# One-hot tables of a graph network kernel: a DRAM layout in four parts, moved for two steps by one DMA

## The edit

The three tables get a leading dimension of four, each part of 32 rows of partitions and one row that is never used, so that the parts don't join to one dimension of 128. One DMA now moves two steps, and so do the loads of `ids` and `dst` in gcn0, whose DRAM layout is as before. The rings of four one-step buffers become two buffers of two steps, with one semaphore each. A load waits until the second step of the pair before last has been used, and a store waits for the second step of its pair. The gathers, the arithmetic and the loads of edge attributes and runs are unchanged.

```diff
+QUARTERS = 4
-        m.edge_hots = dram("edge_hots", [P, STEPS, BATCH * P], BF16)
-        m.dst_hots = dram("dst_hots", [P, STEPS, BATCH * P], BF16)
-        m.next_rows = dram("next_rows", [P, STEPS, BATCH * DIM])
+        m.edge_hots = dram("edge_hots", [QUARTERS, P // QUARTERS + 1, STEPS, BATCH * P], BF16)
+        m.dst_hots = dram("dst_hots", [QUARTERS, P // QUARTERS + 1, STEPS, BATCH * P], BF16)
+        m.next_rows = dram("next_rows", [QUARTERS, P // QUARTERS + 1, STEPS, BATCH * DIM])
...
+        self.pair, self.half = self.q // TWO, self.r % TWO
...
+    def two_tiles(self):
+        return ds(self.total(BATCH, 0), TWO * BATCH)
+
+    def two_steps(self):
+        return ds(self.total(1, -self.half), TWO)
...
+def quarters(table, n):
+
+    return table[:, 0:P // QUARTERS, n.two_steps(), :]
...
+def halves(pairs, width):
+
+    return [t[:, h * width:(h + 1) * width] for t in pairs for h in range(TWO)]
+
+
+def first_of_two(part):
+
+    return lambda n: None if n.half else part(n)
+
+
+def second_of_two(part):
+
+    return lambda n: part(n) if n.half else None
...
 class Hot:
-        self.half = ring_sb(st, "hot_half", RING, [P, BATCH, P], BF16)
+        self.pairs = ring_sb(st, "hot_half", TWO, [P, TWO * BATCH, P], BF16)
+        self.half = halves(self.pairs, BATCH)
-        self.hot_in = ring_sem(st, "hot_in", RING)
+        self.hot_in = ring_sem(st, "hot_in", TWO)
...
-            sp.wait_ge(self.widened, n.total(1, 1))
-            sp.dma_start(self.half[q][:, :, :].rearrange("p b e -> p (b e)").unsqueeze(1), self.m.edge_hots[:, n.step(), :])\
-              .then_inc(self.hot_in[q], 16)
-        return part
+            sp.wait_ge(self.widened, n.total(1, TWO))
+            sp.dma_start(self.pairs[n.pair][:, :, :].rearrange("p b e -> p (b e)").unsqueeze(1), quarters(self.m.edge_hots, n))\
+              .then_inc(self.hot_in[n.pair], 16)
+        return first_of_two(part)
...
 compgcn_pass, gcn0:
-                    sp.wait_ge(rel_hot, n.total(1, 1))
-                    sp.dma_start(ids[q][:, :], m.rel_rows[n.tiles(), :].rearrange("g e -> (g e)")
-                                 .partition_broadcast(HALF_REL)).then_inc(rel_in[q], 16)
+                    sp.wait_ge(rel_hot, n.total(1, TWO))
+                    sp.dma_start(id_pairs[n.pair][:, :], m.rel_rows[n.two_tiles(), :].rearrange("g e -> (g e)")
+                                 .partition_broadcast(HALF_REL)).then_inc(rel_in[n.pair], 16)
...
                     sp.wait_ge(hot_made, n.total(1, 1))
-                    sp.dma_start(m.edge_hots[:, n.step(), :], half[n.q][:, :, :].rearrange("p b e -> p (b e)").unsqueeze(1))\
-                      .then_inc(hot_out[n.q], 16)
+                    sp.dma_start(quarters(m.edge_hots, n), half_pairs[n.pair][:, :, :].rearrange("p b e -> p (b e)").unsqueeze(1))\
+                      .then_inc(hot_out[n.pair], 16)
                     sp.wait_ge(dst_hot, n.total(1, 1))
-                    sp.dma_start(m.dst_hots[:, n.step(), :], dhot[q][:, :].unsqueeze(1)).then_inc(dhot_out[q], 16)
+                    sp.dma_start(quarters(m.dst_hots, n), dhot_pairs[n.pair][:, :].unsqueeze(1)).then_inc(dhot_out[n.pair], 16)
                     sp.wait_ge(taken, n.total(1, 1))
-                    sp.dma_start(m.next_rows[:, n.step(), :], coming[q][:, :, :].rearrange("p b d -> p (b d)").unsqueeze(1))\
-                      .then_inc(next_out[q], 16)
+                    sp.dma_start(quarters(m.next_rows, n), coming_pairs[n.pair][:, :, :].rearrange("p b d -> p (b d)").unsqueeze(1))\
+                      .then_inc(next_out[n.pair], 16)
...
-                    pipeline(sp, (0, load_ids), (0, load_dst), (3, store_hots))
+                    pipeline(sp, (0, first_of_two(load_ids)), (0, first_of_two(load_dst)), (3, second_of_two(store_hots)))
...
 gat_pass (load_dhot and load_hots; attention_pass and gcn1 alike):
-                    sp.wait_ge(dst_rows, n.total(1, 1))
-                    sp.dma_start(dhot[q][:, :].unsqueeze(1), m.dst_hots[:, n.step(), :]).then_inc(dhot_in[q], 16)
+                    sp.wait_ge(dst_rows, n.total(1, TWO))
+                    sp.dma_start(dhot_pairs[n.pair][:, :].unsqueeze(1), quarters(m.dst_hots, n)).then_inc(dhot_in[n.pair], 16)
...
-                pipeline(sp, (0, load_hots), (0, load_runs), (0, load_dhot))
+                pipeline(sp, (0, first_of_two(load_hots)), (0, load_runs), (0, first_of_two(load_dhot)))
```

More of the change, by code:

```diff
@@ L656, in tiles @@
         return ds(self.total(BATCH, 0), BATCH)
-    def step(self):
-        return ds(self.total(1, 0), 1)
+    def two_tiles(self):
+        return ds(self.total(BATCH, 0), TWO * BATCH)
+    def two_steps(self):
+        return ds(self.total(1, -self.half), TWO)
 def pipeline(eng, *parts):
@@ L785, in part @@
             q = n.q
-            act.wait_ge(self.hot_in[q], n.count(16, 16))
+            act.wait_ge(self.hot_in[n.pair], n.count(16, 16))
             wait_past(act, summed, n.before(sums, 0, self.ring - 1))
-            act.activation(self.full[n.of(self.ring)][:, :, :], self.half[q][:, :, :], ACT.Copy).then_inc(self.widened, 1)
+            act.activation(self.full[n.of(self.ring)][:, :, :], self.half[q], ACT.Copy).then_inc(self.widened, 1)
         return part
@@ L828, in compgcn_pass @@
         g = Gather(nc, m, st, table, DIM)
-        rel_in = ring_sem(st, "rel_in", RING)
+        rel_in = ring_sem(st, "rel_in", TWO)
         comp_made, msg_made = st.sem("comp"), st.sem("msg")
@@ L835, in compgcn_pass @@
             rel_loaded, rel_hot, rel_rows = st.sem("rel_loaded"), st.sem("rel_hot"), st.sem("rel_rows")
-            taken, next_out = st.sem("taken"), ring_sem(st, "next_out", RING)
+            taken, next_out = st.sem("taken"), ring_sem(st, "next_out", TWO)
             rel = st.sb("rel", [HALF_REL, 2 * DIM])
-            ids, rhot = ring_sb(st, "ids", RING, [HALF_REL, BATCH * P]), st.pair_sb("rhot", [HALF_REL, BATCH * P])
-            coming = ring_sb(st, "coming", RING, [P, BATCH, DIM])
+            id_pairs, rhot = ring_sb(st, "ids", TWO, [HALF_REL, TWO * BATCH * P]), st.pair_sb("rhot", [HALF_REL, BATCH * P])
+            coming_pairs = ring_sb(st, "coming", TWO, [P, TWO * BATCH, DIM])
+            ids, coming = halves(id_pairs, BATCH * P), halves(coming_pairs, BATCH)
             rel_ps = [m.ps[2 * q:2 * q + 2] for q in range(TWO)]
@@ L843, in compgcn_pass @@
             iota_put, negated, hot_made, hot_wide = st.sem("iota_put"), st.sem("negated"), st.sem("hot_made"), st.sem("hot_wide")
-            dst_in, dst_far, dst_hot = ring_sem(st, "dst_in", RING), st.sem("dst_far"), st.sem("dst_hot")
-            hot_out, dhot_out = ring_sem(st, "hot_out", RING), ring_sem(st, "dhot_out", RING)
+            dst_in, dst_far, dst_hot = ring_sem(st, "dst_in", TWO), st.sem("dst_far"), st.sem("dst_hot")
+            hot_out, dhot_out = ring_sem(st, "hot_out", TWO), ring_sem(st, "dhot_out", TWO)
             minus_row = st.sb("minus_row", [P, 1])
-            half, wide = ring_sb(st, "hot_half", RING, [P, BATCH, P], BF16), ring_sb(st, "hot", TWO, [P, BATCH, P])
-            dst, dhot = ring_sb(st, "dst", RING, [P, BATCH * P]), ring_sb(st, "dhot", RING, [P, BATCH * P], BF16)
-        else:
-            coming = ring_sb(st, "coming", RING, [P, BATCH, DIM])
+            half_pairs, wide = ring_sb(st, "hot_half", TWO, [P, TWO * BATCH, P], BF16), ring_sb(st, "hot", TWO, [P, BATCH, P])
+            dst_pairs, dhot_pairs = ring_sb(st, "dst", TWO, [P, TWO * BATCH * P]), ring_sb(st, "dhot", TWO, [P, TWO * BATCH * P], BF16)
+            half, dst, dhot = halves(half_pairs, BATCH), halves(dst_pairs, BATCH * P), halves(dhot_pairs, BATCH * P)
+        else:
+            coming_pairs = ring_sb(st, "coming", TWO, [P, TWO * BATCH, DIM])
+            coming = halves(coming_pairs, BATCH)
             hot = Hot(m, st, TWO)
@@ L866, in load_dst @@
                 def load_dst(n):
[L867 to L870, removed]
+                    sp.wait_ge(dst_far, n.total(1, TWO))
+                    sp.dma_start(dst_pairs[n.pair][:, :], m.dst_rows[n.two_tiles(), :].rearrange("g e -> (g e)").partition_broadcast(P))\
+                      .then_inc(dst_in[n.pair], 16)
@@ L886, in load_rows @@
-                    sp.dma_start(coming[q][:, :, :].rearrange("p b d -> p (b d)").unsqueeze(1), m.next_rows[:, n.step(), :])\
-                      .then_inc(rel_in[q], 16)
+                    sp.wait_ge(comp_made, n.total(1, TWO))
+                    sp.dma_start(coming_pairs[n.pair][:, :, :].rearrange("p b d -> p (b d)").unsqueeze(1), quarters(m.next_rows, n))\
+                      .then_inc(rel_in[n.pair], 16)
                 if first:
@@ L891, in _ @@
                         sp.dma_start(rel[:, l * DIM:(l + 1) * DIM], a["L0_gnn_rel_emb"][l, 0:HALF_REL, :]).then_inc(rel_loaded, 16)
-                    pipeline(sp, (0, load_ids), (0, load_dst), (3, store_hots))
-                    for q in range(RING):
```

(52 more changed lines are left out.)

5 lines of the change are left out of this document (removed).

## What the kernel has to compute

```python
for l in range(2):                                    # L0, "gcn0" and "gcn1"
    comp = x[src] * rel_emb[l][ridx]
    agg_f = segment_sum(comp * norm * fmask, dst)
    agg_b = segment_sum(comp * norm * bmask, dst)
    x = relu(agg_f @ w_fwd[l] + agg_b @ w_bwd[l] + x @ w_loop[l])
...
msg += relu(concat(x[src], edge_attr_32) @ w1[l] + b1[l]) @ w2[l] + b2[l]   # L1, "msg": mean by dst
...
for layer in range(3):                                # L2, "gat": widths 256, 256, 128, 8 heads
    e = exp(leaky_relu(al_s[src] + al_d[dst]) - m[dst])
    out = segment_sum(e[:, :, None] * xw[src], dst) / segment_sum(e, dst)
...
score = exp(clip((K[src] * Q[dst] * E).sum(-1) / sqrt(8), -5, 5))           # L3, "att"
wV = segment_sum(V[src] * score, dst)
```

## Where the time went without the edit

| what | value |
|---|---|
| median of 3 runs | 8051.47 us |
| profiled execution | 8048.57 us, span 8046.8 us |
| GpSimd (POOL) busy | 5543.6 us, 69% of the span |
| TensorE (PE) busy | 4738.8 us, 59% |
| VectorE (DVE) busy | 3851.3 us, 48% |
| ScalarE (ACT) busy | 1872.9 us, 23% |
| DMA moved | 1012.26 MB, mean 126 GB/s |
| mean granted TensorE clock | 0.693 |

### Its profile

How to read it: one execution, slowest core, us unless ns; L and a number is a source line. 1 busy time by engine, 2 the same in 40 slices (tenths; PEclk the granted TensorE clock), 3 DMA queues, 4 the chain that set the end, 5 groups by cost and what they waited for, 6 DMA issues and landing times. The chain is left out here.

```text
span 8046.8 us, 125410 instructions
## 1 busy us (share of the span) xinstructions
PE 4738.8 (59%) x34986; PEld 3946.5 (49%) x34987; DVE 3851.3 (48%) x11738; ACT 1872.9 (23%) x4889; POOL 5543.6 (69%) x5840
## 2 busy tenths in 40 slices
PE   2555454333356555557777767777666666566665
PEld 2554453333344444435555545555455555466665
DVE  5444432222232111147777757777566666444444
ACT  1433331111112222222222222222222222111111
POOL 3777766777737777737777557777377777277776
PEclk8777765555557777768887877888755555666666
DMA  4666652222223333335555455555344444245553
GB/s 124 199 190 197 194 146 80 76 78 78 78 60 92 92 93 92 84 100 168 167 169 166 119 154 164 170 167 167 95 116 115 115 115 114 72 131 131 132 132 100
DMA packets 730163, 1012.26 MB, mean 126 GB/s; under 512 B 358264, under 2 KB 399288, under 8 KB 729752
## 3 DMA queue, kind: packets, MB, share of 16 engines
q1 hardware_dynamic: 516328, 550.62, 22.8%
q0 software_dynamic: 213552, 458.86, 22.2%
HBM read 912.10 MB, written 96.87 MB: 125 GB/s over the span
## 5 line engine op out<-in xcount | busy, mean ns | idle before, releaser
L750 POOL DMA_INDIRECT gat_rows<-xw_table,gat_index x2496 | 2360.0, 946 | 1074.3 <-issue 726.3
L1982 PE MATMUL bank<-gat_msg_s,gat_hot 128*128 128x264 f32 (+1 forms) x4992 | 1598.2, 482 | 188.6 <-DVE acc L1904 133.9
L1982 PEld LDWEIGHTS bank<-gat_msg_s,gat_hot 128*128 128x128 f32 x4992 | 1154.8, 272 | 459.7 <-DVE acc L1904 208.7
L799 PE MATMUL bank<-gcn_msg_s,gcn_hot 128*128 128x128 f32 x3328 | 647.3, 375 | 682.7 <-DVE acc L809 659.4
L750 POOL DMA_INDIRECT att_rows<-pre_table,att_index x832 | 785.3, 944 | 377.1 <-issue 243.7
L750 POOL DMA_INDIRECT msg_rows<-pre_table,msg_index x832 | 787.1, 946 | 350.7 <-issue 251.7
L750 POOL DMA_INDIRECT gcn_rows<-in_x,gcn_index x832 | 808.5, 972 | 299.0 <-issue 249.0
L750 POOL DMA_INDIRECT gcn_rows<-x_table,gcn_index x832 | 794.7, 955 | 310.6 <-issue 253.2
L799 PEld LDWEIGHTS bank<-gcn_msg_s,gcn_hot 128*128 128x128 f32 x3328 | 616.4, 286 | 710.9 <-DVE acc L809 573.7
L1883 DVE TENSOR_TENSOR gat_msg_s<-gat_rows,bank 128x2112 f32<-128x2112 f32 (+1 forms) x312 | 622.8, 1996 | 6.8 <-ACT bank L1792 0.6
L990 PE MATMUL bank<-gcn_rel,gcn_rhot 100*128 100x128 f32 x1664 | 314.3, 366 | 528.4 <-DVE gcn_rhot L936 528.3
(11 more groups left out here) (304 smaller groups left out, 8533.8 us busy)
## 6 DMA issues: line engine op xcount, KB each, us to landing
gat_hot_half<-edge_hots SPq DMA_DIRECT2D x312, 256.0 KB
gat_dhot<-dst_hots SPq DMA_DIRECT2D x312, 256.0 KB
gcn_dst<-dst_rows SPq DMA_DIRECT2D x104, 512.0 KB, 7.2
gcn_ids<-rel_rows SPq DMA_DIRECT2D x104, 400.0 KB
gat_rows<-xw_table,gat_index POOLq DMA_INDIRECT x2496
edge_hots<-gcn_hot_half SPq DMA_DIRECT2D x104, 256.0 KB, 3.3
dst_hots<-gcn_dhot SPq DMA_DIRECT2D x104, 256.0 KB, 4.8
next_rows<-gcn_coming SPq DMA_DIRECT2D x104, 256.0 KB
```

The source lines that it names most:

```text
L750: pool.indirect_dma_start(self.rows[n.q][:, j, :], None, self.table, bass.IndirectOffsetOnAxis(ap=self.index[n.q][:, j:j + 1], axis=0))\
L799: ins = pe.matmul(place(banks, g, width), hot[:, j, :], msg[:, j, 0:width], start=j == tiles[0], stop=j == tiles[-1])
L1982: ins = pe.matmul(bank_of(n, g)[:, 0:wide], hot[n.q][:, j, :], msg[q][:, j, :], start=j == n.groups[g].start, stop=j == n.groups[g].stop - 1)
```

## A guess before measuring

GpSimd's gathers were taken to bound all seven edge passes; four filled DMA engines would add +260 us, nearly all in gcn0 (+125 to +490; gat nothing to +200), giving 8310 us, between 8055 and 8620; slower 0.75.

## Timing with the edit

Run time went up by 3.2%.

The changed kernel takes 8303.35 us (median of 8 runs, 8290.75 to 8313.08), the kernel before 8050.5 us on the same chips: a ratio of 1.0316, 95% interval 1.0305 to 1.0327. The profiled execution took 8309.34 us with a span of 8307.6 us, 260.8 us longer than before. The forecast of 8310 us lies 7 us off, but only part of what it said of the way there holds.

What follows compares the result with a forecast made beforehand.

Steps and rivals of the forecast that it cites:

- GpSimd bounds every pass, and there is nothing to gain: All seven edge passes: GpSimd's gathers set the pace, can win back at most 23 us; SyncE's issues not on the path.
- The forecast's way to the other side: gcn0: long rows run well over 18.8 GB/s per engine, none fills, gathers go from 972 to 944 ns, 8030 us; faster 0.12.
- The four engines fill up in gcn0: gcn0: four engines need 15 us per step against GpSimd's 10.2, up to +490 us; with cheaper stores 11.4 us, +125.
- the price of the profile: Queue q1 before the change: 53 engine-us per MB, so one 256 KB table costs 14 engine-us.
- the forecast's two upper terms: Extra time at the full price: up to +490 us in gcn0 and up to +200 us over two gat layers.
- The lower price: Rows of 4 KB take a third off the stores: gcn0 11.4 us per step, +125 us; gat nothing.
- The four are the same for every DMA: Table DMAs: if always the same four engines, gcn0's three stores cost 10.5 us per step each, against 2.6 on sixteen.
- Nearly all of it in gcn0: Of +260 us in all, nearly everything falls in gcn0; gat up to +200 us, nothing at the lower price.
- the same sum: gat: two tables 7.0 us plus gathers and runs about 4, so 11 us per step against GpSimd's 10.0.

## Afterwards

### Why the prediction was right in the sum and wrong in its parts

**The main cause.** The change puts the table bytes of SyncE's DMAs on four DMA engines instead of sixteen, and that alone makes the kernel 3.2% slower, 8303 against 8050 us. With the tables in sixteen parts, and everything else of the change kept, it took 8064.25 us, 1.0001 of the time before. The loss has two halves. In the pass gcn0 the four engines are full (109 us, and 12 us more until the next pass begins). In the gat passes the loss is 135 us, and 112 of it hang on VectorE's jumps back in its program. There it waits for a packet of instructions, which now begins 4.2 us into the pause instead of 0.9, and so it stands still twice as long. With a loop body of 32 steps instead of 8, the 112 us were gone.

**"GpSimd bounds every pass, and there is nothing to gain" was right for the kernel before.** Half the DMA instructions and twelve freed engines changed no gather: 970 against 972 ns in gcn0, 945 against 946 in gat. With the tables in sixteen parts, and so with half the DMA instructions and no crowding, the time was 1.0001 of before: SyncE's instructions had not been on the path. The forecast's way to the other side, long rows that run at well over 18.8 GB/s so that no engine fills up and the gathers speed up, came true only in the rate (24 GB/s, below); the engines filled all the same.

**"The four engines fill up in gcn0" was right, its size was not.** Stores of 768 KB per step on four engines, and a sixteenth each of the loads and gathers, were said to need 15 us per step at the price of the profile and 11.4 with rows a third cheaper, against GpSimd's 10.2, so +490 or +125 us; the forecast took +260, nearly all of it here. It measured 1169.9 / 104 = 11.2 us per step, +109. (Two slips change nothing: the gathers' part of the DMA share is 17 engine-us per step where "about 20" was said, and the forecast's two upper terms, 490 us here and 200 in gat, add up to more than its upper bound of 8620.) The term that was mis-sized is the capacity of an engine. The price of 53 engine-us per MB came from the time that packets take, and that isn't capacity: with sixteen parts the same bytes took 63 engine-us per MB and no time was lost. The lower price came near the 11.2 us by luck: it rested on a third off for longer rows, and by the same measure rows of 4 KB on four engines took 51 engine-us per MB and rows of 2 KB took 50. If loads and gathers are spread evenly, one of the four moves 192 KB of tables, 57 of loads and 16 of gathers per step, 265 KB, in 11.2 us. That is 24 GB/s, where the price stood for 18.8. This is an estimate: no row shows the spread, and with the 400 KB load of `ids`, which goes to 100 partitions, on ten engines it would be 280 KB and 25.5 GB/s. The Trainium skill ("DMA: Bandwidth & Descriptors", section "Specifications") gives about 27 GiB/s per engine; both estimates here are below it. That bytes set the pace is shown twice: cut into DMAs of one step, gcn0 took 1166.5 us, and with one of the three stores spread over sixteen engines, the others left where they were, it took 1055.6, at 217 KB per step and 22 GB/s. Why ScalarE and SyncE stood still fits it: a full engine shows up as 15 us of waiting for a store's buffer and as DMA instructions of up to 8.1 us.

**"The four are the same for every DMA" is borne out.** If the tables' DMAs went to other engines in turn, one would expect none to be full: the mean share in gcn0 was 0.51. The Trainium skill ("DMA: Bandwidth & Descriptors", section "Why a DMA increments its semaphore by 16 and not by 1") says that a DMA of SyncE runs on the lowest-numbered k engines, k being the largest number up to 16 that divides the slowest dimension of both sides; the runs with four, eight and sixteen parts agree with it, though no row names an engine.

**"Nearly all of it in gcn0" was wrong.** The forecast gave gat something only if the four engines ran full there too, by the same sum. They had room: 168 GB/s before over 10 us is 1.69 MB per step, two tables of it 0.52 MB on four engines and the rest spread, some 204 kB or 20 GB/s for each of the four, less than gcn0 bore without loss. Yet more than half of the loss came from gat, by something that the sum didn't have: a short transfer that VectorE can't go on without. Once per eight steps it jumps back in its program and stands still; in the first gat pass for 2.9 to 3.5 us with the tables in sixteen parts, 5.1 to 6.1 in eight, 5.7 to 6.8 in four. Before, the pause cost nothing: GpSimd is ahead by the ring of four steps, and its gathers ran on without a gap. In the changed kernel GpSimd, which waits for VectorE's messages before it may fill a buffer again, loses 53 and 67 us over the 11 jumps of the two wide layers, 5 to 6 us each, and 9 us in the narrow one. That VectorE can't catch up because it is busy for 297 of 400 us is an argument that no run tests. With a loop body of 32 steps the pauses were as long but came twice instead of 11 times, and gat fell from 3456 to 3344 us. That the load of `runs` caused the pause was tried and fell: through ScalarE's queue it was 6.2 us as before. The Trainium skill ("Runtime: NRT & Kernel Launch", section "Instruction fetch mechanics") says that a taken branch whose target isn't in the window of two pages forces a DMA fetch of the target before the engine goes on. The trace agrees: one 8 KB packet on the instruction queue begins within each of the 33 pauses, and the packets on that queue fell from 225 to 166 when VectorE jumped 27 times less. It also shows which part of the fetch the tables slow down. The packet itself takes 0.3 to 0.8 us in either kernel, and the 2.1 to 2.3 us from its start to VectorE's next instruction have hardly changed; only the time before its start grew, from 0.9 to 4.2 us, and it was 1.2 us with the tables in sixteen parts and 3.4 us in eight. In one such pause of the changed kernel, in the 4.0 us before the packet, SyncE's loads moved 0.23 MB and the gathers 0.46 MB: by an estimate, with the loads on four engines and the gathers on all, 87 kB on each of the four, 22 GB/s, near what a full engine moved in gcn0. The request for the packet isn't in the trace.

**What is not settled.** Of gat's 135 us, 22 stay with the longer loop; two pauses per pass are left, and table loads and gathers that land later may have a part. The pause grew by 3.1 and 3.6 us on average in the two wide layers, 34 and 39 us over 11 jumps, while 53 and 67 us were lost and the longer loop gave back 44 and 61. So a jump costs more than the pause's growth, as if the slack that hid the first 3 us had gone as well; no run shows why. With four parts but DMAs and buffers of one step the pause was nearly as long (5.7 us) and gat lost 82 us instead of 135. Which engine carries the instruction packet isn't shown, nor why eight parts lengthen the pause almost as much as four. The forecast's total was right to 7 us by luck: the too large share of gcn0 and the missing one of gat cancelled. Its mechanism holds for gcn0 only.

### What to carry to other kernels

A DMA that runs on few engines is judged by the bytes on the fullest engine per step, from all queues together, against the step's time; the mean DMA share says nothing (it fell from 0.67 to 0.51 as the kernel became slower), and a packet's time is no measure of capacity. Instructions come by DMA too, on a queue of their own in the profile: where an engine loops over a long body, look for a pause at the first instruction of the body that the profile puts down to nothing, and for an instruction packet that begins in it; here it doubled when bulk transfers crowded few DMA engines. Such a pause costs nothing as long as the rings hide it, which makes it easy to miss in a profile that looks bound by something else.

### What the runs showed of the hardware that was not expected

- In the first gat pass the pause after a jump back on VectorE is about 3.0 us before, at a mean DMA share of 0.57, and 5.7 to 6.8 us in the changed kernel at a share of 0.56: where the bytes go counts, not how many. In each pause one instruction packet of 8 KB begins, 0.9 us into it before and 4.2 us into it after (means of 33); the next instruction follows 2.1 to 2.3 us behind (means).
- In gcn0 a DMA instruction of SyncE takes mostly 0.33 to 0.38 us before and up to 8.1 us in the changed kernel, the loads of `ids` and `dst` too, whose layout is as before. SyncE issues in order, so it holds up everything behind it.
- By the estimate above, one DMA engine moved some 24 GB/s when full, in rows of 4 KB beside loads and gathers (265 KB in 11.2 us), and 22 GB/s cost nothing (217 KB in 10.15 us).
- Rows of 4 KB instead of 2 KB, and half as many DMAs, changed no time with the tables on all sixteen engines: 1.0001 of before, 0.9991 to 1.0010.
